# A recommendation tower in which the first macro-batch gathers three more features, and pairs are packed later

**Trace summary.** One profiled execution on the slowest core, in us unless ns is written; L12 is line 12 of the kernel. 1 busy time (PEld: TensorE's weight loads), 2 busy tenths in 40 slices (PEclk: granted clock), 3 DMA queues, 4 the chain that ended last, 5 costly groups with the idle time before them and its releaser, 6 DMA issues.

```text
span 380.5 us, 13757 instructions
## 1 busy us (share of the span) xinstructions
PE 346.1 (91%) x6222; PEld 315.3 (83%) x6222; DVE 259.2 (68%) x334; ACT 159.3 (42%) x302; POOL 252.6 (66%) x266
## 2 busy tenths in 40 slices
PE   0585699999999999999999999999999999999996
PEld 0574598998899898998899898997999898997785
DVE  3794688889638991879729892779828993673231
ACT  3655644362345333362354425353353525331311
POOL 3888877777777777777777774777657775772000
PEclk9999699999999999999999999999999999999999
DMA  8999844334233442344223431343314331120000
GB/s 184 256 246 231 220 106 102 111 80 113 64 82 87 108 99 51 94 103 107 74 63 103 106 93 43 81 107 94 88 39 112 103 93 54 54 58 23 3 3 2
DMA packets 18494, 36.52 MB, mean 96 GB/s; under 512 B 5676, under 2 KB 7477, under 8 KB 18436
## 3 DMA queue, kind: packets, MB, share of 16 engines
q1 hardware_dynamic: 9844, 18.59, 19.6%
q0 software_dynamic: 8192, 16.79, 17.8%
q10 hardware_dynamic: 400, 0.26, 0.3%
HBM read 35.61 MB, written 0.01 MB: 94 GB/s over the span
## 4 chain that ended last, share of the span: by engine, by line
PE 82%; DVE 7%; DMA 7%; ACT 2%; issue 2%; SPq 1%; ACTq 0%
PE look L302 22%; PE look L304 19%; PE prod L319 13%; PE mlp L332 11%; PE look L282 7%; PE mlp L338 7%; DMA byj<-in_tbl 5%; DVE hot L600 3%; DMA emb<-in_tbl 2%; PE mlp L327 2%; DVE feats L646 1%; DVE table_lo L587 1%; ACT table_hi L463 1%; PE look L332 1%; PE look L338 1%
## 5 line engine op out<-in xcount | busy, mean ns | idle before, releaser
L260 POOL DMA_INDIRECT rows<-in_tbl,index x256 | 251.6, 983 | 92.0 <-issue 76.0
L600 DVE TENSOR_SCALAR hot<-shifted 125x1056 fp32r<-125x1056 f32 (+3 forms) x200 | 207.3, 1074 | 76.6 <-PE look L304 70.3
L302 PE MATMUL look<-hot,table_hi 125*128 125x256 f32 x720 | 182.4, 293 | 22.8 <-DVE table_lo L587 17.2
L304 PE MATMUL look<-hot,table_lo 125*128 125x256 f32 x720 | 174.1, 282 | 0.0
L302 PEld LDWEIGHTS look<-hot,table_hi 125*128 125x128 f32 x720 | 137.6, 191 | 28.7 <-issue 12.9
L304 PEld LDWEIGHTS look<-hot,table_lo 125*128 125x128 f32 x720 | 137.8, 191 | 0.2
L484 ACT ACTIVATE shifted<-id_rows,shifts 125x512 f32<-125x512 int32 (+1 forms) x96 | 61.0, 685 | 69.1 <-DVE hot L600 67.2
L493 ACT COPY emb<-look 128x256 f32<-128x256 f32 (+1 forms) x96 | 35.3, 457 | 67.2 <-PE look L304 48.8
L319 PEld LDWEIGHTS prod<-emb 128*26 128x26 f32 x4096 | 43.4, 103 | 12.8 <-issue 1.7
L319 PE MATMUL prod<-emb 128*26 128x26 f32 x4096 | 53.2, 191 | 0.8 <-issue 0.3
L332 PE MATMUL mlp<-feats_t,w_sb 128*128 128x256 f32 (+3 forms) x192 | 42.8, 373 | 1.4 <-DVE feats_t L608 0.7
(11 more groups left out here) (44 smaller groups left out, 69.2 us busy)
## 6 DMA issues: line engine op xcount, KB each, us to landing
id_rows<-in_ids_t SPq DMA_DIRECT2D x40, 256.0 KB
rows<-in_tbl,index POOLq DMA_INDIRECT x256
emb<-in_tbl SPq DMA_DIRECT2D x8, 448.0 KB
id_rows<-in_ids_t SPq DMA_DIRECT2D x8, 128.0 KB
byj<-in_tbl SPq DMA_DIRECT2D x2, 448.0 KB
byj<-in_tbl SPq DMA_DIRECT2D x1, 560.0 KB
w_sb<-in_w SPq DMA_DIRECT2D x2, 256.0 KB
w_sb<-in_w SPq DMA_DIRECT2D x1, 512.0 KB
```

The lines of the kernel that those rows point to most:

```text
L260: nc.gpsimd.indirect_dma_start(out=rows[r][:, i * DIM:(i + 1) * DIM], out_offset=None, in_=tables[f], in_offset=bass.IndirectOffsetOnAxis( ...
L302: nc.tensor.matmul(half, table_hi[k + i][0:ROWS_P, c, :], seen, start=(c == 0 and i == 0), stop=False, skip_group_check=True)
L304: last = nc.tensor.matmul(half, table_lo[k + i][0:ROWS_P, c, :], seen, start=False, stop=(c == CHUNKS[k] - 1), skip_group_check=True)
L600: nc.vector.tensor_scalar(hot[x % HOTS][0:ROWS_P, 0:pieces * PIECE].rearrange("p (a b) -> p a b", b=PIECE), shifted[use % 2][0:ROWS_P, 0:p ...
```

**Old kernel.**

| what | value |
|---|---|
| time, median of three | 384.14 us |
| the profiled execution: time / span | 382.3 / 380.5 us |
| TensorE busy | 346.1 us (91%) |
| VectorE busy | 259.2 us (68%) |
| GpSimd busy | 252.6 us (66%) |
| ScalarE busy | 159.3 us (42%) |
| chain that ended last | TensorE 82%, VectorE 7%, DMA 7% |

**Computes.**

```python
e = jnp.stack([tbl_0[ids[:, 0]], ..., tbl_26[ids[:, 26]]], axis=1)   # 2048 x 27 x 128
dot = jnp.einsum('bnd,bmd->bnm', e, e)
z = dot.reshape(2048, 27 * 27)[:, idx]         # idx: the pairs j > i, 351
h = jnp.concatenate([z, dense_ctx], axis=1)    # 367 columns
h = jnp.maximum(h @ W_top1 + b_top1, 0.0)      # 512
h = jnp.maximum(h @ W_top2 + b_top2, 0.0)      # 256
y = h @ W_top3
```

**Change tried.** Three things change. The first macro-batch looks up only the first eight one-hot features; the other three (those whose tables come in last) are gathered for its two tiles as a fifth group of three, so tiles 0 and 1 have 19 gathers each and all others 16. The tables come in at seven places instead of four, the last three with their rounding and rests within macro-batch 0, and the weights after the last of them. On VectorE, the pairs of macro-batch m-1 are packed behind the one-hot rows of group 0 of macro-batch m+1 instead of ahead of them.

```diff
+N_EARLY = 8
+def row_groups(t):
+    ng = FEATURES - N_ONE_HOT
+    return [(f, GROUP) for f in range(0, ng, GROUP)] + [(ng + N_EARLY, N_ONE_HOT - N_EARLY)] * (t < 2)
...
-    RING = 2 * TG - 1
+    RING = 7
...
+        places += [byj[:, :, :, :].rearrange("p h j i -> p (h j i)"), h1[:, :, :].rearrange("p n b -> p (n b)"),
+                   w1_sb[:, :, :].rearrange("p c n -> p (c n)"), w2_sb[:, :, :].rearrange("p c n -> p (c n)")]
+        PLACE = [0, 1, 2, 3, 4, 5, 6, 0, 4, 6, 5]
...
 def _(sp):
-                if STAGE_USE[k] > 0:
-                    before = max(x for x in range(k) if STAGE[x] == STAGE[k])
-                    sp.wait_ge(lo_made, before + 1)
+                if PLACE[k] in PLACE[:k]:
+                    sp.wait_ge(lo_made, PLACE.index(PLACE[k]) + 1)
...
+            for g in range(EARLY):
+                load_ids(0, g)
+                load_table(2 * g)
+                load_table(2 * g + 1)
+            load_ids(1, 0)
+            load_ids(1, 1)
+            for k in range(N_EARLY, NO):
                 load_table(k)
-            load_ids(1, 0)
+            load_ids(1, 2)
...
+            sp.wait_ge(lo_made, NO)
             load_weights()
...
 def _(pool):
-            for t in range(TILES):
-                for g in range(TG):
...
+            for use, (t, g) in enumerate(turns):
+                r = use % RING
+                if use >= RING:
+                    pool.wait_ge(turned_rows, use - RING + 1)
+                first, n = row_groups(t)[g]
+                for i in range(n):
...
 def _(pe), macro(m):
                 turn_rows(2 * m)
-                look_up(m, 4)
-                look_up(m, 5)
+                if m > 0:
+                    look_up(m, 4)
+                    look_up(m, 5)
...
 def _(act), macro(m):
-                copy_turned(2 * m + 1, 0, TG if m < LAST else TG - 1)
+                copy_turned(2 * m + 1, 0, None if m < LAST else TG - 1)
+                if m == 0:
+                    for k in range(N_EARLY, NO):
+                        round_table(k)
...
 def _(dve), macro(m):
-                make_hot(m, 4, 3)
-                make_hot(m, 5)
+                if m > 0:
+                    make_hot(m, 4, 3)
+                    make_hot(m, 5)
+                if m < LAST:
+                    make_hot(m + 1, 0)
+                if m > 1:
+                    copy_y(m - 2)
                 if m > 0:
                     pack_pairs(m - 1, 0, 2)
                 if m == LAST:
-                    copy_y(m - 2)
                     return
-                make_hot(m + 1, 0, 0, 2)
-                if m > 1:
-                    copy_y(m - 2)
-                make_hot(m + 1, 0, 2)
                 make_hot(m + 1, 1)
...
                 make_hot(m + 1, 3, 3)
+                if m == 0:
+                    for k in range(N_EARLY, NO):
+                        make_rest(k)
                 make_hot(m + 1, 4, 0, 3)
```

More of the change, by code:

```diff
@@ L51, in build @@
     NG, NO = len(gathered), len(one_hot)
+    order = gathered + one_hot
     MACROS = ids_t.shape[0]
@@ L79, in build @@
     UNITS = [CHUNKS[k] // 2 for k, n in GROUPS]
-    FIRST_UNIT = [sum(UNITS[:g]) for g in range(NGR + 1)]
-    UPM = FIRST_UNIT[-1]
     PIECES = [2 * n * MACRO // PIECE for k, n in GROUPS]
@@ L84, in build @@
     assert all(tables[f].shape[0] == ROWS_P * c for f, c in zip(one_hot, CHUNKS)) and N2 == 2
-    STAGE = [k % 4 for k in range(NO - 1)] + [3]
-    STAGE_USE = [STAGE[:k].count(STAGE[k]) for k in range(NO)]
-    bank_uses = [("look", 0, g) for g in range(4)]
+    EARLY = N_EARLY // 2
+    looks = [(m, g) for m in range(MACROS) for g in range(EARLY if m == 0 else NGR)]
+    look_no = {x: i for i, x in enumerate(looks)}
+    first_unit, units = {}, 0
+    for m, g in looks:
+        first_unit[m, g] = units
+        units += UNITS[g]
+    turns = [(t, g) for t in range(TILES) for g in range(len(row_groups(t)))]
+    turn_no = {x: i for i, x in enumerate(turns)}
+    index_at, rows_due, columns, counts = [], [], 0, [0] * RING
+    for i, (t, g) in enumerate(turns):
+        index_at.append(columns)
+        columns += row_groups(t)[g][1]
+        counts[i % RING] += 16 * row_groups(t)[g][1]
+        rows_due.append(counts[i % RING])
+    bank_uses = [("look", 0, g) for g in range(EARLY)]
     for m in range(MACROS):
[L93 to L96, removed]
+        for h in range(2):
+            bank_uses += [("turn", 2 * m + h, g) for g in range(len(row_groups(2 * m + h)))]
+            after = [(m, 4), (m, 5), (m + 1, 0), (m + 1, 1)] if h == 0 else [(m + 1, 2), (m + 1, 3)]
+            bank_uses += [("look", *x) for x in after if x in look_no]
     use_of = {u: i for i, u in enumerate(bank_uses)}
@@ L110, in build @@
         table_lo = [sb(f"table_lo{k}", [P, CHUNKS[k], DIM], f32r) for k in range(NO)]
-        index = sb("index", [P, TILES * NG], i32)
+        index = sb("index", [P, columns], i32)
         rows = [sb(f"rows{r}", [P, GROUP * DIM]) for r in range(RING)]
@@ L128, in build @@
         y_row = sb("y_row", [1, MACRO])
[L131 to L137, removed]
+        places = [emb[2][:, :, :, :].rearrange("p q s f -> p (q s f)")[:, i * 1024:(i + 1) * 1024] for i in range(3)]
+        places += [byj[:, :, :, :].rearrange("p h j i -> p (h j i)"), h1[:, :, :].rearrange("p n b -> p (n b)"),
+                   w1_sb[:, :, :].rearrange("p c n -> p (c n)"), w2_sb[:, :, :].rearrange("p c n -> p (c n)")]
+        PLACE = [0, 1, 2, 3, 4, 5, 6, 0, 4, 6, 5]
+        coming = [places[PLACE[k]][0:ROWS_P, 0:CHUNKS[k] * DIM].rearrange("p (c d) -> p c d", c=CHUNKS[k])
+                  for k in range(NO)]
         look = [ctx.enter_context(nc.psum_tensor(f"look{i}", [P, BANK], f32)) for i in range(BANKS)]
@@ L148, in build @@
         weights_in = sem("weights_in")
-        stage_in = [sem(f"stage_in{s}") for s in range(4)]
+        table_in = [sem(f"table_in{k}") for k in range(NO)]
         hi_made = sem("hi_made")
@@ L178, in load_table @@
             def load_table(k):
-                if STAGE_USE[k] > 0:
-                    before = max(x for x in range(k) if STAGE[x] == STAGE[k])
-                    sp.wait_ge(lo_made, before + 1)
+                if PLACE[k] in PLACE[:k]:
+                    sp.wait_ge(lo_made, PLACE.index(PLACE[k]) + 1)
                 rows_of = tables[one_hot[k]].rearrange("(p c) d -> p c d", c=CHUNKS[k])
                 for lo, hi in ((0, 112), (112, ROWS_P)):
-                    sp.dma_start(stage(k)[lo:hi, :, :], rows_of[lo:hi, :, :]).then_inc(stage_in[STAGE[k]], 16)
+                    sp.dma_start(coming[k][lo:hi, :, :], rows_of[lo:hi, :, :]).then_inc(table_in[k], 16)
             def load_ids(m, g):
                 k, n = GROUPS[g]
-                use = m * NGR + g
+                use = look_no[m, g]
                 if use >= 2:
@@ L212, in store_last_y @@
                              y_row[0:1, h * P:(h + 1) * P]).then_inc(y_out, 16)
[L214 to L222, removed]
-                load_table(k)
-            load_ids(1, 0)
+            for g in range(EARLY):
[5 more added lines that the diff above has]
+            for k in range(N_EARLY, NO):
+                load_table(k)
+            load_ids(1, 2)
+            load_ids(1, 3)
+            load_ids(1, 4)
+            load_ids(1, 5)
+            sp.wait_ge(lo_made, NO)
             load_weights()
-            for m in range(1, MACROS):
+            for m in range(2, MACROS):
+                load_ids(m, 0)
                 for g in range(1, NGR):
@@ L230, in _ @@
                     store_y(m - 3)
-                if m < LAST:
-                    load_ids(m + 1, 0)
             store_y(LAST - 2)
@@ L250, in _ @@
             pool.wait_ge(index_in, 16)
-            for t in range(TILES):
-                for g in range(TG):
[L253 to L263, removed]
+            for use, (t, g) in enumerate(turns):
[4 more added lines that the diff above has]
+                for i in range(n):
+                    at = index_at[use] + i
+                    nc.gpsimd.indirect_dma_start(
+                        out=rows[r][:, i * DIM:(i + 1) * DIM], out_offset=None, in_=tables[order[first + i]],
+                        in_offset=bass.IndirectOffsetOnAxis(ap=index[:, at:at + 1], axis=0),
+                    ).then_inc(rows_in[r], 16)
         @block.tensor
@@ L274, in open_bank, with turn_rows @@
                 return look[i % BANKS]
-            def turn_rows(t, first=0, last=TG):
-                for g in range(first, last):
-                    r = (t * TG + g) % RING
+            def turn_rows(t, first=0, last=None):
+                for g in range(first, len(row_groups(t)) if last is None else last):
+                    use = turn_no[t, g]
                     bank = open_bank(("turn", t, g))
-                    pe.wait_ge(rows_in[r], 16 * GROUP * ((t * TG + g) // RING + 1))
-                    for i in range(GROUP):
```

(63 more changed lines are left out.)

**Forecast.** Before 43 us arriving tables bound the first macro-batch, then nearly always busy TensorE, with GpSimd's gapless gathers close behind. Late rows +5.6, lower clock +1.0 and hidden packing -5.1 sum to +1.5: 385.6 us, range 381.0 to 389.5.

**Effect.** The edit cost 1.3% of the run time.

The changed kernel takes 389.01 us (median of 20 runs) against 383.88 us for the kernel before beside it (20 runs): ratio 1.0128, 95% interval 1.0108 to 1.0148. It is slower by 5.1 us. A run more than 1.5% above the fastest of its kernel counts as slow and stays out of the ratios, so that a ratio can differ from the quotient of the medians. The profiled execution took 390.44 us with a span of 388.6 us; the 8.1 us by which this span exceeds the one before is therefore some 3 us more than the typical difference.

What follows compares the result with a forecast made beforehand.

Steps and rivals of the forecast that it cites:

- The order on VectorE: Packing behind a group of one-hot rows should be hidden: six times 0.85, about -5.1 us.
- Start: First macro-batch to tile 2: time saved on look-ups turns into waiting for rows; +5.6 us, plus about +1 for lower clock.
- late rows of tile 2: Tile 2 needs 54 gathers, not 48; its last transposes end near 84.7 us instead of 79.04: +5.6 us.
- the lower clock: After tile 2's wait TensorE probably runs some us at 0.21 against 0.12 us per product: about +1 us.
- The saved look-up products: Macro-batch 0 loses 52 products of 0.12 us, 6.2 us, and their wait for the last table; TensorE starts earlier.
- the weights might cost something: A late weight load behind the last table could cost some us more, since the next ids stand behind it.
- The way to the other side: Gathers run ahead of 1.25 us each, or packing hides 1.2 us per macro-batch without clock loss: about 380.6 us; faster 0.28.

**Why the forecast had the direction right and the size wrong.**

The forecast was +1.5 us (385.6, at most 389.5); measured was +5.1 us, 389.01. The main cause of the slower time is that the six extra gathers stand ahead of the rows that TensorE needs first. GpSimd starts one gather every 1.25 us and had next to no lead: before the change the 48th gather started at 74.24 us and the transposes that need it at 77.07, and a gather's rows took 2.5 us to land where little else was loading. Tile 2 now waits for the 54th gather instead of the 48th. With four of these gathers taken away and all other work kept (two features of the first macro-batch left out), the kernel took 383.3 us, 5.7 us less. The step of the forecast that failed is another one: the gain from the new order on VectorE, put at 5.1 us, was 2.0 us.

- **The order on VectorE: this step failed.** It was put at -5.1 us: six macro-batches at 0.85, more than the 0.76 of wait that the profile showed for each, and nothing for the last macro-batch. The kernel before with the new order alone took 382.3 us instead of 384.2: -2.0 us (-3.0 by the ratio, 95% interval -1.8 to -4.1). With the new order in all macro-batches but the last it took 380.7 us: -3.5 us, 0.6 each (-4.1 by the ratio, -2.7 to -5.6, so that by itself the size per macro-batch isn't shown to be wrong). The term that the forecast left out is the last macro-batch. There the new order puts packing behind the copy of y, which waits for layer 3, and TensorE's transposes of the pairs, next in its order, wait for packing. Putting the old order back there in the changed kernel took it from 389.0 to 386.9 us. In the profile of the changed kernel the granted clock also falls to 0.83 in the 10 us that follow; other runs with this order have the same wait without the fall, so the fall is not a sure part of the cost. The diff showed this swap; the forecast read only the macro-batches where it helps.
- **Start: right in the mechanism and nearly in the sum.** The forecast put the cost at the start at +6.6 us (5.6 for late rows of tile 2, 1.0 for the lower clock). The changed kernel against the kernel before with only the new VectorE order, which differ in the gathers, the loading and the look-ups of the first macro-batch, gives 389.0 - 382.3 = 6.8 us (7.9 by the ratios). The saved look-up products and the earlier start of tiles 1 and 2 turned into 16.2 us of waiting for rows in three tiles.
- **That the sum came near was in part luck, for two errors in it offset each other.** The 54th gather was put at 81.75 us and its landing 2.45 us later. In the profile it started at 79.56, with fewer long gathers ahead of it, and landed 5.73 us later, while weights and ids came in (DMA engines 94% busy from 75 to 80 us). With the weights moved behind it and the ids ahead of them the rows landed 2.51 us after the start; what that saves of the whole isn't settled (386.5 us, 2.5 us less by the medians, 0.8 by the ratios). That the weights might cost something was named in the forecast, but for the ids behind them, not for the gathers beside them.
- **The lower clock: seen, its share of the whole not settled.** The profile shows 0.50 of full clock from 80 to 90 us and products of 0.21 instead of 0.12 us. With idle matmuls through the wait the clock stayed at 1.00 and the 32 products behind it took 3.8 instead of 6.1 us, 2.2 where the forecast had 1.0; the time, 387.95 us, was 1.1 us less by the medians and 1.5 more by the ratios.
- **The sum.** By the medians +6.8 - 2.0 = +4.8, against +5.1 measured: of the 3.6 us that the forecast's +6.6 - 5.1 = +1.5 missed, the order makes up 3.1. By the ratios +7.9 - 3.0 = +4.9, and the order makes up 2.1, the start 1.3. Either way the order is the larger part.
- **The way to the other side** needed gathers that run ahead or a hidden packing of 1.2 us each. The 54th gather did start 2.2 us ahead, but its rows took 3.3 us longer to land than forecast.

**What to carry to other kernels.**

Work that moves from a busy engine to an idle-looking one is free only if that engine has a lead at that moment: GpSimd was busy 66% of the span, yet from 46 to 90 us one gather started about every 1.25 us, one right behind the other, and tile 2's rows had, by an estimate from the figures above, some 0.3 us to spare. Look up where the new place in an order stands in the first and the last turn of the loop too: here the order gained 0.6 us a turn and lost about 2 in the last. The part that helped, with the last turn kept and TensorE kept busy through the wait of tile 0, brought the kernel before to 378.3 us, ratio 0.984 (0.9785 to 0.9892).

**What the runs showed of the hardware.**

The length of a gather on GpSimd depends on what VectorE does beside it. It takes 0.94 us alone; in the changed kernel these two took longer just when VectorE subtracted tables (first GpSimd, then VectorE; start us, duration us):

```profile
68.94 1.53 POOL L281 DMA_INDIRECT rows<-in_tbl,index  x1 [0.30 <-issue]
70.77 2.23 POOL L281 DMA_INDIRECT rows<-in_tbl,index  x1 [0.30 <-issue]
```

```profile
68.43 1.22 DVE L624 TENSOR_TENSOR table_lo<-h,table_hi 125x1024 fp32r<-125x1024 f32 x1
69.56 2.62 DVE L624 TENSOR_TENSOR table_lo<-w_sb,table_hi 125x1024 fp32r<-125x1024 f32 x2
```

A gather also took longer beside one-hot instructions alone, in their form of 1024 columns (0.69 us each); the same two engines again:

```profile
26.82 1.26 POOL L281 DMA_INDIRECT rows<-in_tbl,index  x1 [0.31 <-issue]
```

```profile
25.62 1.42 DVE L637 TENSOR_SCALAR hot<-shifted 125x1024 fp32r<-125x1024 f32 x2
27.27 0.69 DVE L637 TENSOR_SCALAR hot<-shifted 125x1024 fp32r<-125x1024 f32 x1 [0.24 <-PE look L325]
```

Of the first 38 gathers 12 took over 1.2 us before the change and 7 after it (5 to 8 in five other runs with the same gathers and one-hot rows). With the one-hot rows of macro-batch 0 written with 1056 columns (1.1 to 1.25 us an instruction) there were 3, and each of the 3 lies beside a subtraction. So the short form of the one-hot instruction holds up gathers too. How much sooner the 54th gather starts without it isn't settled: 77.26 us, against 77.86 to 80.00 in six runs with the short form and 54 gathers. The Trainium skill, "GPSIMD Engine Reference", section "8. Key points", says that GpSimd shares its memory interfaces with VectorE, with contention when VectorE works in a 2-port mode or with two inputs from that memory. The trace agrees for the two inputs, which the subtraction has (gathers of 1.53 and 2.23 us). The short form's long gathers would fit the other case, but that this form is a 2-port mode no run here shows.

The rows of a gather landed 2.5 to 2.6 us after its start with the weights held back and 4.2 to 5.7 us beside them, though they are issued by different engines. The Trainium skill, "DMA: Bandwidth & Descriptors", section "Queues, rings and completion order", says that each DMA engine takes turns between the queues that it has work for. The trace agrees in so far as moving the load away took the delay away (2.51 instead of 5.73 us); the turns themselves no run here shows.
